# Layer normalisation: who adds epsilon, and which semaphore each reader of the scale waits for

## The diff under test

VectorE adds epsilon to the variance itself, in one more small instruction behind each chunk's statistics. It signals the means (`mean_made`) ahead of that instruction and the variance (`var_made`) behind it. GpSimd negates the means on the first signal and takes the power on the second. `rstd_made` now comes with the power, and a new `shift_made` with the shift; VectorE waits for the former as before, ScalarE for the latter.

```diff
             def scales(name, chunks=range(NCH)):
 
                 for c in chunks:
-                    pool.wait_ge(var_made, scales_at(name, c))
+                    pool.wait_ge(mean_made, scales_at(name, c))
+                    if scales_at(name, c) > 1:
+                        pool.wait_ge(shift_made, scales_at(name, c) - 1)
                     part = normed_tiles(name, c)
                     tiles = slice(part.start, part.stop)
-                    link(pool.tensor_scalar(var_eps[:, tiles], moments[:, tiles, 1], 1.0, LN_EPS, ALU.mult, ALU.add))
                     pool.tensor_scalar(neg_mean[:, tiles], moments[:, tiles, 0], -1.0, 0.0, ALU.mult, ALU.add)
-                    link(pool.tensor_tensor(rstd[:, tiles], var_eps[:, tiles], minus_half[:, tiles], ALU.pow))
-                    pool.tensor_tensor(shift[:, tiles], neg_mean[:, tiles], rstd[:, tiles], ALU.mult).then_inc(rstd_made, 1)
+                    pool.wait_ge(var_made, scales_at(name, c))
+                    pool.tensor_tensor(rstd[:, tiles], var_eps[:, tiles], minus_half[:, tiles], ALU.pow).then_inc(rstd_made, 1)
+                    pool.wait_ge(rstd_made, scales_at(name, c))
+                    pool.tensor_tensor(shift[:, tiles], neg_mean[:, tiles], rstd[:, tiles], ALU.mult).then_inc(shift_made, 1)
...
             def normalise(name, src, dst, c):
 
-                act.wait_ge(rstd_made, scales_at(name, c))
+                act.wait_ge(shift_made, scales_at(name, c))
...
             def statistics(src, c, name=None):
+                nonlocal normed
+                normed += 1
                 tiles = normed_tiles(name, c)
+                part = slice(tiles.start, tiles.stop)
                 for t in tiles:
                     ins = dve.bn_stats(stats[:, t, :], src[:, t, :])
                 link(ins)
                 for t in tiles:
                     ins = dve.bn_aggr(moments[:, t, :], stats[:, t, :])
-                ins.then_inc(var_made, 1)
+                ins.then_inc(mean_made, 1)
+                dve.wait_ge(mean_made, normed)
+                dve.tensor_scalar(var_eps[:, part], moments[:, part, 1], LN_EPS, None, ALU.add).then_inc(var_made, 1)
```

More of the change, by code:

```diff
@@ L292, in build @@
         rstd_made = sem("rstd_made")
+        shift_made = sem("shift_made")
+        mean_made = sem("mean_made")
         xn_dve = sem("xn_dve")
@@ L1322, in along_tiles @@
                 return ap.unsqueeze(1).to_broadcast([P, NT, ap.shape[1]])
+            normed = 0
             def statistics(src, c, name=None):
+                nonlocal normed
+                normed += 1
                 tiles = normed_tiles(name, c)
+                part = slice(tiles.start, tiles.stop)
                 for t in tiles:
```

## The program it belongs to

```python
def _layernorm(x, axis=-1, eps=1e-05):
    m = jnp.mean(x, axis=axis, keepdims=True)
    v = jnp.var(x, axis=axis, keepdims=True)
    return (x - m) / jnp.sqrt(v + eps)

x = x + L0_gnn(_layernorm(x), adj)     # graph attention, G0
x = x + L0_ffn(_layernorm(x))          # mixture of 8 experts, F0
x = x + L1_gnn(_layernorm(x), adj)     # three attention layers, G1a to G1c
x = x + L1_ffn(_layernorm(x))          # mixture of 6 experts, F1
x = x + L2_gnn(_layernorm(x), adj)     # G2; normalises its own output too ("in G2")
x = x + L2_ffn(_layernorm(x))          # one linear layer, F2
x = x + L3_gnn(_layernorm(x), adj)     # G3
x = x + L3_ffn(_layernorm(x))          # mixture of 16 experts, top 2, F3
```

## The kernel as it stood

| | |
|---|---|
| median of 3 runs | 562.47 us |
| the profiled execution | 563.1 us, its span 561.3 us |
| TensorE matmuls busy | 462.2 us (82%) |
| VectorE busy | 323.5 us (58%) |
| ScalarE busy | 189.1 us (34%) |
| GpSimd busy | 133.2 us (24%) |
| chain that ended last | PE 54%, DVE 16%, POOL 9%, issue 9%, ACT 7%, DMA 3% |
| of that chain, `rstd` on GpSimd (L584) | 1% |

### Its profile

How to read it: one execution, slowest core, us unless ns; L and a number is a source line. 1 busy time by engine, 2 the same in 40 slices (tenths; PEclk the granted TensorE clock), 3 DMA queues, 4 the chain that set the end, 5 groups by cost and what they waited for, 6 DMA issues and landing times.

```text
span 561.3 us, 10159 instructions
## 1 busy us (share of the span) xinstructions
PE 462.2 (82%) x3607; PEld 406.1 (72%) x3619; DVE 323.5 (58%) x986; ACT 189.1 (34%) x450; POOL 133.2 (24%) x229
## 2 busy tenths in 40 slices
PE   0889979999999989989979999887799730299970
PEld 0749949899877979979857877875599420299960
DVE  3699475442366839559645437576396780055543
ACT  2650144435315042150246544012321311066632
POOL 5073031001030000000110005024400357356670
PEclk9989999999989999999989998997799955599995
DMA  8651000101010000000000150039000001430104
GB/s 297 280 117 19 1 1 10 39 20 38 12 28 2 1 1 1 1 1 1 1 1 24 30 179 0 2 99 327 25 1 1 2 24 52 126 95 27 47 17 152
DMA packets 30914, 29.49 MB, mean 53 GB/s; under 512 B 4745, under 2 KB 26958, under 8 KB 30868
## 3 DMA queue, kind: packets, MB, share of 16 engines
q1 hardware_dynamic: 27828, 24.60, 13.8%
q0 software_dynamic: 2752, 4.08, 2.8%
q10 hardware_dynamic: 288, 0.20, 0.2%
HBM read 22.86 MB, written 6.98 MB: 53 GB/s over the span
## 4 chain that ended last, share of the span: by engine, by line
PE 54%; DVE 16%; POOL 9%; issue 9%; ACT 7%; DMA 3%; POOLq 0%; SPq 0%; ACTq 0%; DVEq 0%
PE ps L793 20%; PE ps L911 9%; POOL y_rows L631 5%; POOL x_sorted L626 3%; DVE stats L1327 3%; PE ps L867 2%; PE ps L676 2%; PE ps L893 2%; PE ps L868 2%; PE ps L869 2%; PE ps L831 2%; PE ps L755 2%; PE ps L702 1%; DVE prob L1411 1%; POOL rstd L584 1%
## 5 line engine op out<-in xcount | busy, mean ns | idle before, releaser
L793 PE MATMUL ps<-wh_rest,prob 128*128 128x129 f32 x880 | 104.3, 276 | 0.7
L793 PEld LDWEIGHTS ps<-wh_rest,prob 128*128 128x128 f32 x880 | 100.9, 192 | 2.7 <-ACT wh_rest L1171 1.3
L1504 DVE SCALAR_TENSOR_TENSOR x<-ps,disp,x 128x128 f32<-128x128 f32 (+1 forms) x154 | 42.5, 343 | 55.2 <-PE ps L911 55.2
L582 POOL TENSOR_SCALAR var_eps<-moments 128x4 f32<-128x4 f32 (+3 forms) x24 | 5.0, 210 | 257.8 <-DVE moments L1330 257.6
L1215 ACT ACTIVATE w_in<-ps,w_exp 128x512 f32<-128x512 f32 (+1 forms) x84 | 49.5, 635 | 46.2 <-PE ps L869 40.1
L911 PE MATMUL ps<-w_exp,w_in 128*128 128x128 f32 (+1 forms) x484 | 59.5, 284 | 0.0
L911 PEld LDWEIGHTS ps<-w_exp,w_in 128*128 128x128 f32 (+1 forms) x484 | 57.8, 196 | 0.3
L1420 DVE SCALAR_TENSOR_TENSOR prob<-ps,factors,maskT 128x1408 f32<-128x1408 f32 x35 | 56.6, 1675 | 0.0
L1177 ACT ACTIVATE hp_exp<-hp 128x384 f32<-128x384 f32 (+1 forms) x20 | 9.9, 496 | 136.1 <-DVE hp L1430 136.1
L1134 ACT ACTIVATE xn<-x,shift,rstd 128x128 f32<-128x128 f32 x52 | 22.0, 482 | 76.3 <-POOL shift L585 76.3
L631 POOL DMA_INDIRECT y_rows<-prob x37 | 36.0, 972 | 27.7 <-issue 16.4
(11 more groups left out here) (246 smaller groups left out, 837.2 us busy)
## 6 DMA issues: line engine op xcount, KB each, us to landing
w_in<-in_L_ffn_w SPq DMA_DIRECT2D x2, 2048.0 KB, 11.9
prob<-in_adj SPq DMA_DIRECT2D x4, 677.0 KB, 8.9
x_sorted<-dot_junk SPq DMA_DIRECT2D x1, 2368.0 KB, 10.2
w_exp<-in_L_ffn_W SPq DMA_DIRECT2D x16, 128.0 KB, 2.1
spare<-in_adj SPq DMA_DIRECT2D x2, 677.0 KB, 12.1
w_exp<-in_L_ffn_expert_w SPq DMA_DIRECT2D x18, 64.0 KB, 1.8
maskT<-x_sorted SPq DMA_DIRECT2D x1, 768.0 KB, 8.7
maskT<-x_sorted SPq DMA_DIRECT2D x1, 704.0 KB, 6.9
```

The lines of the kernel that those rows point to most:

```text
L793: m = pe.matmul(ps[:, bank, (t - t0) * AW:(t - t0 + 1) * AW], prob[j % PROBS_AHEAD][:, cols(t)], wh_scaled[:, j, :], start=first and t == ...
L1504: ins = dve.scalar_tensor_tensor(x[0:r, t, :], tile_out(t, r), disp[0:r, t, bass.ds(e, 1)], x[0:r, t, :], ALU.mult, ALU.add)
```

## Forecast, written ahead of the run

The prediction took most of the span to be TensorE's, with the change acting only at the seams between parts. Its terms, -0.3 - 0.7 - 0.4 = -1.4 us, gave 561.0 us, range 558.0 to 564.5 us.

## Timing with the edit

About level: a run takes 0.45% less time than it did.

The changed kernel takes 559.56 us, the median of 20 runs (556.12 to 561.33), against 561.13 us for 20 runs of the kernel before (558.3 to 565.48). The medians lie 1.6 us apart. The recorded ratio of the two sets of runs, which is not the ratio of the medians, is 0.9955 with a 95% interval of 0.9936 to 0.9975: 2.5 us less, between 1.4 and 3.6 us. Both kernels vary by more than that from run to run.

The account below looks back on a forecast made before the run.

Parts of the forecast that it names:

- An exposed chunk saves 0.2 us ahead of the power and 0.28 us because VectorE needn't wait for the shift.: Last chunk at each seam: about 0.5 us gained where VectorE ends last, some 0.2 us where ScalarE does.
- F0, F1 and F3 gain 0.1 us each.: Normalisations of F0, F1 and F3: -0.1 us each, -0.3 us in the sum.
- 0.4 us is lost and 0.5 us won: F0, F1, F3: two earlier chunks on VectorE's path lose 0.4 us, the exposed last chunk wins 0.5 us.
- The third round gains 0.7 us.: G2's normalised output, F2 and G3's last chunk: about -1.1 us, +0.4 us for added instructions, so -0.7 us.
- G0 gains 0.4 us, part of which the mask loads may swallow.: At G0, GpSimd's three chunks follow one another: -0.4 us allowed, part perhaps swallowed by the mask loads behind.
- G1a and G2 gain nothing.: In G1a and G2 TensorE has 5.13 us of other work beside the normalisation, so no gain.
- The prediction's rival: All 24 chunks: added instruction on the path costs 4.6 us, ending near 567 us; slower by over 1% had chance 0.02.

## Looking back

### Why the prediction was right on the whole and wrong in its parts

The prediction was 561.0 us, 1.4 us below the 562.47 us it had for the kernel before, in a range of 558.0 to 564.5 us, with 0.95 on no change beyond 1%. The time came out at 559.56 us, with a ratio of 0.9955 (0.9936 to 0.9975), or 2.5 us. The medians of 20 runs each lie 1.6 us apart. Sign and range were right, and so was that the change would stay under 1%. That the size came out near is in part luck: the direct effects that the traces show add up to 0.7 us, half of what the prediction summed, and the rest of the measured difference is something that it did not have.

The main cause of the gain lies in two of the places where a normalisation is exposed: the start (G0) and the third round. With the change left in these nine chunks alone, the kernel took 558.48 us against 560.56 us, a ratio of 0.9959 (0.9935 to 0.9982), as much as with all 24. With the change in F0, F1 and F3 alone it took 561.07 us, a ratio of 1.0004 (0.9976 to 1.0032). What the change does directly at these two places is 0.43 + 0.59 us, and that much is shown. In all ten traces ScalarE's second group of G0 starts 4.95 to 4.96 us after the first statistics with the old code there (five traces) and 4.52 to 4.53 us with the new (five). In the third round the first use of the scale follows its statistics by 4.27 to 4.28 us with the old code and 3.74 to 3.75 us with the new. How it comes to 2 us and more is not settled, as the last point says.

- *An exposed chunk saves 0.2 us ahead of the power and 0.28 us because VectorE needn't wait for the shift.* Right. From the end of the statistics to the normalising, F3's last chunk took 1.68 us before (442.15 to 443.83). It now takes 1.18 us for VectorE (439.43 to 440.61), 0.50 us less, and 1.46 us for ScalarE, which ends it (to 440.89). GpSimd's two instructions ahead of the power became one, and that one runs beside VectorE's addition.
- *F0, F1 and F3 gain 0.1 us each.* Wrong in sign: they gained 0.06 us in F0 and lost 0.15 us in F1 and 0.22 us in F3, +0.31 us instead of -0.3 us. The cost was sized rightly, 0.4 us for two chunks: the statistics of the second chunk of F0 start 4.16 us after those of the first before, and 4.35 us after, 0.19 us for the added instruction. What failed is the step "0.4 us is lost and 0.5 us won". The last chunk won 0.47 us in F0, but 0.29 us in F1 and 0.21 us in F3. In F3 the chain goes through ScalarE's tile, which still waits for the shift and starts only 0.22 us sooner. The prediction had named this split and then used the larger number for all three.
- *The third round gains 0.7 us.* Right by rows: -0.54 us where VectorE waits for the scale, -0.25 us where ScalarE ends the first half of F2, +0.44 us for the added instructions on VectorE's path, -0.24 us at G3's last chunk, -0.59 us together. The whole stretch differs by only 0.13 us between the two traces, because TensorE's slow stretches fall at different places in it: ten matmuls of G3 near its end took 1.38 us before and 2.39 us after. With the change there alone the ratio was 0.9981 (0.9953 to 1.0008), 1.1 us, which cannot tell the two apart.
- *G0 gains 0.4 us, part of which the mask loads may swallow.* Right as to the seam, 0.43 us, and nothing swallowed it: between the trace with only the third round changed and the one with G0 changed too, whose TensorE rates are alike there, the long matmuls of the first attention start 0.45 us sooner after the first statistics. With the change in G0 alone the ratio was 0.9975 (0.9947 to 1.0003), 1.4 us.
- *G1a and G2 gain nothing.* No run contradicts it. The same 5 us of TensorE work (5.13 us before, 5.18 us after) stands beside G1a's normalisation. From its first statistics to VectorE's maximum of f2, G1a took 13.13 us before and 13.23 us after, and G2's stretch to the statistics of its output 25.76 us in both.
- *What the sum left out: TensorE's rate.* The seams add up to -0.43 + 0.31 - 0.59 = -0.7 us, and the interval of the measured gain begins at 1.4 us by the ratio. In the pair of profiled runs the surplus lies before the first attention: 3.09 us in all, of which 0.43 us is the seam. Fourteen matmuls there took 2.87 us in one and 1.83 us in the other, and from 37 to 40.5 us the kernel before had the granted clock at 0.50, 1.2 GHz, and the changed one at 1.00. Neither goes with the code every time. The fall at 37 us, 1.7 us, came in two of three traces with the old code in G0 and in none of three with the new, but with 46 idle transposes ahead of G0 it came in the changed kernel and not in the kernel before. The earlier full rate came in two of three runs with the change in G0 and in none of three without it. Both fit an effect of the change and don't prove it. Idle TensorE work ahead of G0 was to remove it. With it, the change was worth 0.3 us between medians, and nothing by the ratios, in a pair that hid G0's seam, and 0.6 us between medians, 1.2 us by the ratios, in a pair that did not. All this lies nearer to the seams' sum than to 2.5 us, but the runs of each kernel spread over 5 to 8 us. Against 81 further runs of the kernel before, made beside the experiments, from 560.3 to 560.72 us in the medians of their three groups, the changed kernel's 559.56 us is 0.7 to 1.2 us less, so a part of the surplus may be the sample. How much of it the change causes stays open.

The prediction's rival, an added instruction on the path in all 24 chunks and a time near 567 us, was wrong: in G0 and the third round more was won than added.

### What to carry to other kernels

When a small producer feeds two consumers at different moments, signal each with what it needs, and then look which consumer ends last: the gain is that of the slower one, here 0.22 us and not 0.5 us. A helper's work that is moved to another engine is free only where that engine waits. A shift of less than a microsecond should be read at the seams of several traces, where it repeats to some hundredths, and not from the total, in which TensorE's slow stretches move by more.

### What the runs showed of the hardware that was not expected

- Stretches of the same code take one of a few times, by where TensorE's slow stretches fall. F1 from ScalarE's copy of the router's rows to the next part's matmuls took 53.40 us in the kernel before and 49.99 us in the run with only the third round changed, and its code was the same in both. From VectorE's first product of the first attention to F0's first statistics, code that no run changed took 29.97 or 29.98 us in seven of the ten traces and 31.65 us in three. The Trainium skill, in "TensorE: Matmul & The Clock Gate", section "What's actually happening", has "the default state is throttled, and activity releases the throttle"; the traces agree: in the kernel before with 38 idle transposes at its start, TensorE stood idle for 2.78 us and, four matmuls later, for 1.17 us, and the granted clock, 1.00 from 14 to 15 us, was 0.50 from 16 to 18 us.
- The granted clock of the kernel before reads full in the first 20 us, where the matmuls' own times say half. Eight matmuls of G0 took 1.94 us in the kernel before, in a stretch that reads 1.00, and 1.16 us when 46 idle transposes ran up to them. The two levels are to be told there by the mean time of one instruction.
- Work that only keeps TensorE busy paid nothing that can be told from zero over the whole kernel: with 38 idle transposes at the start the ratio was 0.9994 (0.9958 to 1.003), though they won 0.9 us at the start of the traced run.
